# Moving the output share of four attention stages inside their pipeline, with other filler counts and a deeper last stage

## The diff under test

In the attention function `send` for the groups m = 0, 1 and 3 is issued by TensorE after `weigh_1` and ahead of the first `shift`, where it stood after the second half of `score` (for m = 2 it stays). In a1 the norms that prepare the batch two ahead come one group later on VectorE, and GpSimd's root for them comes after one more piece of its own work. Filler counts change: 92 to 54 at the start of b1, 27 to 40 in a2 behind its first flip, more at the end of most stages, and 48 new ones in the opening. In the router some small buffers get 128 rows, cleared first. In the ternary stage `gather` runs two tiles behind `rise` instead of one and ahead of `turn`, `store` three behind instead of two, and the norm of rows, the statistics and the roots near the stage's start change places.

```diff
--- before.py
+++ after.py
@@ -272,7 +272,7 @@
          "unit": 56}
 
 
-IDLE = {"a1": (20, 20, 8, 6), "a2": (27, 26, 11, 11), "b1": (92, 17, 11, 24), "b2": (34, 17, 11, 20)}
+IDLE = {"a1": (20, 20, 8, 6), "a2": (40, 26, 11, 11), "b1": (54, 17, 11, 24), "b2": (34, 17, 11, 20)}
 
 
 def attention(kit, tag, heads_d, masked, kv, scale, own, pre, affine=None, ctx_affine=None,
@@ -465,10 +465,10 @@
                 if not last:
                     low_kv(b + 1)
                     low_q(b + 1)
+                mask(pool, b, 2, 0)
+                mend(b, 1)
                 if entry and more and not last:
                     first_root(b + 2, 1)
-                mask(pool, b, 2, 0)
-                mend(b, 1)
                 mask(pool, b, 3, 0)
                 mend(b, 2)
                 if masked:
@@ -741,9 +741,9 @@
                         store(b - 1)
                     if entry and ahead and m == 0:
                         first_statistics(b + 2, 0, kit.xo)
-                    if entry and ahead and m == 1:
+                    if entry and ahead and m == 2:
                         first_norm(b + 2)
-                    if entry and ahead and m == 2:
+                    if entry and ahead and m == 3:
                         second_norm(b + 2)
                     if m == 2 and ahead:
                         back(b + 2)
@@ -914,6 +914,8 @@
                         score(b, m + 1, 0)
                     if not (first and m == 0):
                         weigh_1(b, m - 1)
+                    if m == 3 or m < 2 and not first:
+                        send(b, m - 2)
                     if first and m == 0:
                         warm(pe, kit, idle, counts[3])
                     shift(b, m, 0, more)
@@ -929,8 +931,6 @@
                         project_v(b, 1)
                     if m == 3 and not last:
                         project_v(b + 1, 0)
-                    if m == 3 or not first and m != 2:
-                        send(b, m - 2)
                     if m == 2 and not last:
                         project(b, m + 2)
                     shift(b, m, 1, more)
@@ -956,7 +956,7 @@
             send(B, -2)
             warm(pe, kit, ps_front[:, 0:P], 20 if d == 32 else 24)
             send(B, -1)
-            warm(pe, kit, ps_front[:, 0:P], 9)
+            warm(pe, kit, ps_front[:, 0:P], 14)
 
     fetch.end()
     for s_ in (set_up, set_up_v, rows_in):
@@ -982,7 +982,7 @@
     pieces = 8
     width = SLOT // pieces
     seen = 2 * TB
-    with ExitStack():
+    with ExitStack() as ctx:
         work = Space(nc, "open", [kit.slot_ranges[1][0], kit.slot_ranges[1][1]])
         gain = work.take("gain", [P, C])
         offset = work.take("offset", [P, C])
@@ -1011,6 +1011,7 @@
         def piece(k):
             return slice(k * width, (k + 1) * width)
 
+        idle = ctx.enter_context(nc.psum_tensor("open_idle", [P, P], F32))[:, :]
         with nc.Block() as block:
 
             @block.sync
@@ -1046,6 +1047,11 @@
                 for n, k in enumerate((3, 7)):
                     pool.wait_ge(varied.sem, varied.at(0, k))
                     pool.tensor_tensor(rstd[:, :], spread[:, :], kit.power[:, 0:seen], ALU.pow).then_inc(rooted.sem, 1)
+
+            @block.tensor
+            def _(pe):
+                pe.wait_ge(powered.sem, powered.at(0, 8))
+                warm(pe, kit, idle, 48)
 
             @block.scalar
             def _(act):
@@ -1372,7 +1378,7 @@
                 fall(u)
                 if u % FT == 2 and u + FT < total:
                     flip(u // FT + 1)
-            warm(pe, kit, ps_t[0][:, 0:P], 8 if final else 74)
+            warm(pe, kit, ps_t[0][:, 0:P], 14 if final else 74)
 
     fetch.end()
     rows_in.end(1)
@@ -1510,8 +1516,8 @@
         edge = [work.take(f"edge{k}", [P, CK]) for k in range(2)]
         highest = work.take("highest", [P, CK])
         tmp = [work.take(f"tmp{k}", [P, CK, E, E]) for k in range(2)]
-        gates_t = [work.take(f"gates_t{s}", [E, CHUNK]) for s in range(2)]
-        b2 = work.take("b2", [E, C])
+        gates_t = [work.take(f"gates_t{s}", [P, CHUNK]) for s in range(2)]
+        b2 = work.take("b2", [P, C])
         ps_y = ctx.enter_context(nc.psum_tensor(f"{tag}_ps_y", [P, CHUNK], F32))
         ps_s = ctx.enter_context(nc.psum_tensor(f"{tag}_ps_s", [P, CK, P], F32))
         ps_rank = ctx.enter_context(nc.psum_tensor(f"{tag}_ps_rank", [P, CK, P], F32))
@@ -1551,7 +1557,7 @@
         const_in.begin(1)
         for s_ in (*x_here, turned, taken, owed, added):
             s_.begin(1)
-        set_up.begin(2)
+        set_up.begin(5)
         varied.begin(3)
         rooted.begin(1)
         normed.begin(1)
@@ -1583,13 +1589,15 @@
         def _(sp):
             sp.dma_start(bias[:, :], dram["rb2"].broadcast_to([P, E])).then_inc(rows_in.sem, 16)
             sp.dma_start(kit.ctx_t[:, :], dram["ctx_t"]).then_inc(ctx_in.sem, 16)
-            sp.dma_start(b2[:, :], dram["b2"].rearrange("o (e c) -> (o e) c", e=E)).then_inc(const_in.sem, 16)
             for c in range(NCH):
                 fetch.load(sp, c)
                 n = 1 + c // 2
                 part = c % 2
                 sp.dma_start(routing.w_raw[n % 2][part][:, :],
                              dram[("w_up", "w_down")[part]][n * P:(n + 1) * P, :]).then_inc(w_here[n % 2][part].sem, 16)
+                if c == 0:
+                    sp.wait_ge(set_up.sem, set_up.at(0, 5))
+                    sp.dma_start(b2[0:E, :], dram["b2"].rearrange("o (e c) -> (o e) c", e=E)).then_inc(const_in.sem, 16)
             sp.wait_ge(ctx_in.sem, ctx_in.at(0, 1))
             sp.wait_ge(scattered.sem, scattered.at(0, TOP * NT))
             for n in range(2):
@@ -1613,6 +1621,9 @@
             root(0)
             pool.memset(routing.ones[:, :], 1.0).then_inc(set_up.sem, 1)
             pool.memset(before[:, 0, :], 0.0).then_inc(set_up.sem, 1)
+            pool.memset(b2[:, :], 0.0).then_inc(set_up.sem, 1)
+            for g in gates_t:
+                pool.memset(g[:, :], 0.0).then_inc(set_up.sem, 1)
             for c in range(NCH):
                 if c + 1 < NCH:
                     root(c + 1)
@@ -1634,9 +1645,10 @@
 
             def take_gates(c):
                 act.wait_ge(turned.sem, turned.at(c, 1))
+                act.wait_ge(set_up.sem, set_up.at(0, 5))
                 if c >= 2:
                     act.wait_ge(owed.sem, owed.at(c - 2, 1))
-                act.activation(gates_t[c % 2][:, :], ps_h[c % 2][0:E, :], ACT.Identity).then_inc(taken.sem, 1)
+                act.activation(gates_t[c % 2][0:E, :], ps_h[c % 2][0:E, :], ACT.Identity).then_inc(taken.sem, 1)
 
             flip_out(0)
             for c in range(NCH):
@@ -1877,6 +1889,7 @@
                     if c + 1 < NCH and f == 2:
                         flip(c + 1)
             turn_scores(NCH - 1)
+            pe.wait_ge(set_up.sem, set_up.at(0, 5))
             pe.wait_ge(const_in.sem, const_in.at(0, 1))
             turn_gates(0)
             turn_gates(1)
@@ -2287,7 +2300,7 @@
                     fall(n, q)
                     if q == 0 and more:
                         flip(n + 1)
-            warm(pe, kit, ps_t[:, 0, 0:P], 18)
+            warm(pe, kit, ps_t[:, 0, 0:P], 26)
 
     fetch.end()
     for s_ in (tallied, mapped, listed):
@@ -2605,6 +2618,7 @@
                 if t % 2 == 0 and 0 < t < NT - 2:
                     flip(t // 2 + 1)
                 gather(t, 1)
+            warm(pe, kit, ps_t[:, 0, 0:P], 5)
 
     fetch.end()
     for s_ in (rows_in, row_moved, planted, zeroed):
@@ -2906,7 +2920,7 @@
                         judge(c + 1)
                     if more and n == 7:
                         turn_scores(c + 1)
-            warm(pe, kit, ps_t[:, 0, 0:P], 8)
+            warm(pe, kit, ps_t[:, 0, 0:P], 13)
 
     fetch.end()
     for s_ in (varied, rooted, normed, flipped, shaped, cut, scored, judged, grown, gated, up, bent, hid_cut, down, stored):
@@ -3375,9 +3389,11 @@
             root(2)
             for n in range(NT):
                 even = n % 2 == 0
-                if even and n // 2 + 3 < pairs:
+                if even and n and n // 2 + 3 < pairs:
                     root(n // 2 + 3)
                 make_whole(n)
+                if n == 0:
+                    root(3)
                 if even and n // 2 + 2 < pairs:
                     rows_whole(n // 2 + 2)
 
@@ -3541,24 +3557,25 @@
             units(1)
             gauge(2)
             statistics(2)
-            norm(2)
             for n in range(NT):
                 even = n % 2 == 0
                 hide(n)
-                if even and n // 2 + 3 < pairs:
+                if n > 2:
+                    store(n - 3)
+                if even and n and n // 2 + 3 < pairs:
                     statistics(n // 2 + 3)
                 measure(n)
                 if n == 0:
                     plant(2)
+                    norm(2)
+                    statistics(3)
                 if even and n // 2 + 2 < pairs:
```

(15 more changed lines are left out.)

## What the kernel has to compute

```python
def _mha(x, y, ...):                      # layer 0, twice (a1: masked, y = x; a2: y = context), 16 heads of 32
    q, k, v = heads of _ln(x) @ wq, _ln(y) @ wk, _ln(y) @ wv
    a = softmax(q @ k.T * D ** -0.5)      # then masked where causal
    x_out = x + (a @ v).reshape(...) @ li1_w + li1_b
    ...
def _L1_xattn_ref(x, z, Wq, Wkv, Wo):     # b1, 16 heads of 16
    return (softmax(Q @ K.T * SCALE) @ V).reshape(B, xN, DIM) @ Wo.T
def _L2_xattn_ref(...):                   # b2, the same with biases
def _L3_ffn_ref(x, w_gate, w_up, w_down): # the last stage, "ternary"
    gate = silu(_bitlinear(x, w_gate)); up = _bitlinear(x, w_up)
    return _bitlinear(gate * up, w_down)  # activations rounded to 8 bits by row, weights to -1, 0, 1
```

## Where the time went without the edit

| | |
|---|---|
| median of 3 executions | 2549.1 us (2546.91 to 2553.36) |
| the profiled execution | 2541.39 us, span 2539.4 us |
| busy: TensorE (PE) / its weight loads (PEld) | 2267.7 us (89%) / 1762.9 us (69%) |
| busy: VectorE (DVE) / ScalarE (ACT) / GpSimd (POOL) | 1738.7 us (68%) / 1093.7 us (43%) / 644.6 us (25%) |
| granted TensorE clock, mean | 0.963 |

### One profiled run, no edit

The page is one execution under the profiler, slowest core; times in us unless marked ns, Lnnn a source line. Parts: engine busy times, 40 slices in busy tenths (PEclk is TensorE's granted clock), DMA queues, the critical chain, the costliest instruction groups (busy, mean ns, idle before and its releaser), DMA issues. The chain is left out here.

```text
span 2539.4 us, 50492 instructions
## 1 busy us (share of the span) xinstructions
PE 2267.7 (89%) x19245; PEld 1762.9 (69%) x19245; DVE 1738.7 (68%) x3228; ACT 1093.7 (43%) x1713; POOL 644.6 (25%) x719
## 2 busy tenths in 40 slices
PE   6999999999989988999998888999988888999866
PEld 4666678766569856999985544888864546888743
DVE  5677657566655566787737776677657775887776
ACT  3444445344435443666614443333334443221565
POOL 2333312122211143242123332000112221000257
PEclk9999999999999998999979999999999999999978
DMA  3111100000001132665410000000000000001000
GB/s 136 51 62 74 62 27 19 11 10 8 4 9 45 47 106 88 224 221 209 171 55 24 30 29 9 7 7 7 7 21 16 16 16 3 5 3 52 1 9 25
DMA packets 41910, 122.35 MB, mean 48 GB/s; under 512 B 5960, under 2 KB 21215, under 8 KB 33440
## 3 DMA queue, kind: packets, MB, share of 16 engines
q1 hardware_dynamic: 33168, 76.46, 8.7%
q0 software_dynamic: 8592, 43.85, 5.1%
HBM read 91.17 MB, written 29.10 MB: 47 GB/s over the span
## 5 line engine op out<-in xcount | busy, mean ns | idle before, releaser
L683 DVE TENSOR_REDUCE a_top<-a_ps_unit 128x4 f32<-128x1024 f32 x128 | 156.9, 1226 | 175.9 <-PE a_ps_unit L835 175.2
L552 ACT ACTIVATE b_probs<-b_ps_unit 128x1024 f32<-128x1024 f32 x128 | 131.3, 1026 | 279.7 <-PE b_ps_unit L853 278.9
L552 ACT ACTIVATE a_probs<-a_ps_unit 128x1024 f32<-128x1024 f32 x128 | 131.6, 1028 | 249.3 <-PE a_ps_unit L857 249.3
L683 DVE TENSOR_REDUCE b_top<-b_ps_unit 128x4 f32<-128x1024 f32 x128 | 157.0, 1226 | 106.3 <-PE b_ps_unit L835 106.1
L448 POOL TENSOR_TENSOR b_o_lo<-b_o_one,b_o_hi 128x256 fp32r<-128x256 f32 x64 | 46.5, 727 | 391.4 <-ACT b_o_hi L558 391.4
L853 PE MATMUL b_ps_unit<-b_qk 32*128 32x256 f32 x1024 | 92.4, 429 | 53.3 <-DVE b_top L683 37.0
L448 POOL TENSOR_TENSOR a_o_lo<-a_o_one,a_o_hi 128x256 fp32r<-128x256 f32 x64 | 47.3, 738 | 336.1 <-ACT a_o_hi L558 336.1
L853 PE MATMUL a_ps_unit<-a_qk 32*128 32x256 f32 x1024 | 91.8, 427 | 30.0 <-DVE a_top L683 18.3
L704 DVE RECIPROCAL a_o_one<-a_ps_out 128x256 f32<-128x256 f32 x64 | 111.9, 1749 | 8.1 <-PE a_ps_out L891 5.7
L129 PE MATMUL experts_ps_h<-experts_x_t_hi,w_hi 128*128 128x256 f32 x368 | 108.0, 293 | 8.9 <-DVE experts_x_t_lo L2183 8.9
L702 DVE RECIPROCAL b_o_one<-b_o_one 128x256 f32<-128x256 f32 x64 | 112.2, 1753 | 2.2
(11 more groups left out here) (553 smaller groups left out, 7627.7 us busy)
## 6 DMA issues: line engine op xcount, KB each, us to landing
regions<-a_zero SPq DMA_DIRECT2D x16, 1024.0 KB, 5.3
late_w_raw_up<-w_up SPq DMA_DIRECT2D x7, 1028.0 KB, 6.8
late_w_raw_down<-w_down SPq DMA_DIRECT2D x7, 1024.0 KB, 4.9
results<-experts_y_out SPq DMA_DIRECT2D x23, 256.0 KB, 4.1
raw<-w_f SPq DMA_DIRECT2D x32, 128.0 KB, 2.3
raw<-w_tree SPq DMA_DIRECT2D x16, 256.0 KB, 2.8
raw<-w_swiglu SPq DMA_DIRECT2D x16, 240.5 KB, 2.7
w_ternary<-w_ternary SPq DMA_DIRECT2D x1, 3072.0 KB, 12.1
```

Source lines behind the costliest of these rows:

```text
L552: act.activation(probs[t][:, :, :], ps_unit[:, :, S:2 * S], ACT.Exp, scale=scale).then_inc(exped.sem, 1)
L683: dve.tensor_reduce(top[:, i, :].rearrange("p (j r) -> p j r", r=32)[:, :, at_top], ps_unit[:, :, 0:S], AX.X, ALU.max).then_inc(maxed.sem, 1)
```

## Measured

Change in run time: -0.61%.

The change made the kernel faster: 2528.6 us median (2526.36 to 2534.4), against 2548.01 us (2544.34 to 2553.36) for the kernel before, timed beside it. The ratio is 0.9939, with a 95% interval of 0.9911 to 0.9966. The profiled execution after took 2534.4 us, the slowest of its four, with a span of 2532.1 us.

A forecast was written before the change was run, and what follows sets the result against it. In the attentions one chain was taken to set the pace: row products, maxima on VectorE, shifted scores, exponentials, row products again. 16 - 5 + 2 + 6 + 5 + 1 = 25 us less gave 2524 us; for overlap 2526 us, range 2513 to 2541.

The forecast's parts named there:

- The step on the output share in b1 and b2: Attentions b1 and b2: moving the output share ahead of the first shift gives 0.3 to 0.6 us per share, 16 us less.
- The step on a2: Attention a2: a share of 0.86 us overfills the 0.38 us gap ahead of the shift, so it loses 5 us.
- The step on a1: Attention a1: with longer projections and its norms spread better, it wins 2 us.
- The step on b1's start: Start of b1: 92 fillers end after the normed rows are ready, 54 end before; 6 us less.
- The step on the last stage: Ternary stage: with the gather two tiles behind it no longer waits for ScalarE's copy; VectorE nearly as loaded, 5 us less.
- The step on the other fillers and small moves: Fillers other than those at b1's start, and the small moves: together 1 us less.

## Review

### Why the time fell by 0.6%, and where the prediction went wrong

**The outcome was in the range, the main cause was not the one forecast.** The prediction said 2526 us, in a range of 2513 to 2541, and faster; 2528.6 us was measured. That the two are so close is luck: the prediction put 16 of its 25 us on moving the output share in b1 and b2, and 1 us on all the fillers but those at b1, and the measured cause is the reverse. The main cause is the fillers at the ends of stages (small products whose results nobody reads), which keep TensorE's clock from falling. With those alone, 5 to 8 more at each end, the kernel took 0.9932 of the time before (0.9911 to 0.9953). With all the filler counts changed and nothing else it took 2525.11 us, 0.9918 (0.9892 to 0.9945). With the fillers at the starts alone it was 0.9992 (0.9969 to 1.0014), and with the share alone 1.002 (0.9996 to 1.0043).

**How fillers at a stage's end save time.** At a seam, the place where one stage ends and the next begins, TensorE stood still until the next stage's code began: 0.9 to 1.0 us behind the attentions, 0.8 to 0.9 us behind the second feed-forward and swiglu, and 1.15 us behind the experts. Behind such a gap the granted clock often fell from 2.4 to 1.2 GHz. With the longer ends the gaps are 0.30 to 0.43 us. I read seven seams in each trace: behind a1, a2, the second feed-forward, the experts, b1, b2 and swiglu. In the five traces with the short ends, the first fillers of the next stage took more than 0.125 us each (at the full clock it is 0.117: 36 in 4.21 us) in 25 of 35 cases, behind the experts and b2 in every one. In the three traces with the long ends it was 1 of 21. The Trainium skill, in "TensorE: Matmul & The Clock Gate" under "What's actually happening", says that the default state is throttled and that activity releases the throttle; by that rule work without a result is worth issuing, and these traces agree.

Two more seams have other ends and are not in that count. Behind the tree the gap fell from 0.78 to 0.30 us, and the clock was full behind it in all eight traces. Behind the wide attention the gap stayed at 0.82 us or more with either end, and in all eight the clock was at its lower level within 3 us of the last stage's first filler. And the longer ends do two things at once, they add work and shorten the gap; no run parts the two.

**What the lower clock costs.** The granted clock is either half or full, so the time that an execution spends at the lower level is twice the shortfall of its mean clock, times its span. The kernel before was executed 52 times beside the experiments, in 2531.46 to 2560.18 us. By their mean clocks these executions spent 157 to 235 us at the lower level, and the two go together closely (correlation 0.99): an execution with 10 us more at the lower clock took 3.7 us longer. With the longer ends alone the time at the lower clock was 53 us less in the mean, which by this line, continued a little past its end, is worth 20 us, and the mean span was 16 us less. So the clock accounts for the whole of the gain. In single traces the time at the lower level was 188.2 us before, 226.3 with 54 fillers at b1 alone, 178.2 with the starts alone and 137.4 with the ends alone. The Trainium skill, in "TensorE: Matmul & The Clock Gate" under "Terms", puts the penalty at the throttled time times 1 less the clock's share, 0.5 here; the measured 0.37 is less and decides. That stages at the lower clock were in part limited by other engines would fit it, but no run tests that. Of the 137.4 us left with the longer ends, 62 lie behind b2, most of them in the last stage, and 41 between a2 and b1.

**What the other parts are worth at equal clock.** About that line the 52 executions scatter by only 1 us, where their spans scatter by 7. So each part can be judged at equal time at the lower clock, an estimate from the mean clock and span of each execution, with a 95% interval:

| changed alone | executions | against the kernel before, at equal clock |
|---|---|---|
| the output share | 12 | 0.6 us less (0.7 either way) |
| the last stage | 10 | 5.7 us less (0.7) |
| 54 fillers for 92 at b1 | 10 | 2.1 us less (0.7) |
| the fillers at the starts, those 54 included | 12 | 2.8 us less (0.7) |

**The step on the output share in b1 and b2: the place was right, the size not, and a2 took back what came of it.** The share is one group's part of the output projection; a batch has four groups of heads, and for three of them the share was moved ahead of the first shift, the product that follows the row maxima. The prediction took 0.3 to 0.6 us for each of 46 shares (the code moves 44), 16 us in all. From its first transposed maxima to the fillers at its end b1 took 2.5 us less with the share alone, and b2 5.9 us less in the whole change (269.6 to 263.7 us), so 8.4 us in place of 16. Groups 0 and 3 gave 0.24 to 0.51 us each. Group 1 gave nothing (8.09 to 8.15 us, and 8.20 to 8.15). The forecast read one group 0 and took it for all three. In group 1 four short transposes stand where 0 and 3 have a projection of V, so the share there had hardly made the shift late. In the kernel before, in b2:

```profile
1979.81 1.23 DVE L683 TENSOR_REDUCE b_top<-b_ps_unit 128x4 f32<-128x1024 f32 x1 [0.70 <-PE b_ps_unit L835]
...
1981.20 0.71 PE L853 MATMUL b_ps_unit<-b_qk 32*128 32x256 f32 x8
```

The maxima end at 1981.04 and the shift starts 0.16 us behind them, against 0.62 us in group 0.

**The step on a2 held.** A share of 0.86 us was forecast to overfill a smaller gap and to cost 5 us; the stage took 280.3 us in the whole change against 274.3, both at the full clock, so 6 us more. **The step on a1 was wrong in sign.** It said 2 us less. In the whole change the stage took 303.7 us, against 300.8 to 301.1 in three kernels without it that spent as long at the lower clock there, so some 3 us more. The share alone accounts for 0.8 us of that; the norms one group later are the likely rest, but no run isolates them. Together the share's effects in the four stages add up to 1.6 us less, and at equal clock the whole kernel with the share alone is 0.6 us faster: it is worth next to nothing.

Its median was above that of the kernel before because its 12 executions ran at a mean clock of 0.959 against 0.962. Whether the share brings that about is not shown. In its trace b2 spent 17.1 us at the lower clock, and in that of the whole change b1 spent 22.8; in the six traces without the moved share neither stage spent more than 3.4.

**The step on b1's start took the clock as given.** It said that 92 fillers are too many and that 54 give 6 us. From the end of the experts' last product to b1's first row maxima it took 34.0 to 35.7 us with 92 fillers at 1.2 GHz, 31.3 to 31.4 with 54 at 1.2 GHz, 31.1 with 92 at 2.4 GHz, and 30.8 with 54 at 2.4 GHz. So the number did cost 3 to 4 us where the clock was low, but a full clock heals the same delay, and the two gains don't add. The prediction divided 18.99 by 92, got 0.206 us, and didn't ask why one filler cost nearly twice as much as elsewhere (0.12 us: 9 in 1.11 us). That was the place where the profile before showed the main cause.

**The step on the last stage held.** It said 5 us; alone it gave 0.9977 (0.9959 to 0.9995), 2538.12 against 2543.53 us, and 5.7 us at equal clock. Of 25.2 us of waits for ScalarE's copy 2.2 were left. VectorE came in as a limit, as forecast, with 10.4 us of waits for its maxima; GpSimd was as busy.

**The step on the other fillers and small moves was the largest miss.** It put them at 1 us. The filler counts without any moved work gave 18 us by the medians, 2525.11 against 2543.53, most of it from the ends of stages.

**Where the whole change stands.** Its 0.9939 is no better than the filler counts alone (0.9918), and the two intervals overlap. In its profiled run the granted clock was 0.63 from 1560 to 1620 us, where before it was 0.97. That is across the seam behind b1, in the one long-end case of 21 that was slow, and part of why that run was the slowest of four. Nor were the router's cleared buffers tried alone; from the router's first product to the experts' first it took 119.7 us before and 120.4 after, and 118.6 to 123.7 in the other six traces.

### What to carry to other kernels

Divide the time of identical small products by their number all through the trace: where the quotient doubles, the engine is at its lower clock, and the idle gap ahead of that stretch is the place to look. Here each microsecond at the lower clock cost 0.37 us. Try fillers in the last microsecond of a stage, until the next stage's code begins, and count the seams that keep the full clock. Set the span of each execution against its mean granted clock before comparing kernels: here that took the scatter from 7 us to 1 us, and showed parts that the medians hid. Before moving work into a gap, read every group in which it moves, with the place that it leaves, for each position has its own gain.

### What was not expected of the hardware

A gap of 0.9 us at a stage's end was followed by the lower clock in 7 of 10 cases behind a1 and a2, and one of 0.34 us in none of 6. The difference between them is 5 fillers, 0.56 us of work. And the same kernel met different stretches at the lower clock from run to run: behind a2, three kernels that are identical up to there (the kernel before, the one with 54 fillers at b1, the one with the last stage changed) had 36 fillers take 6.4, 6.8 and 4.2 us. Fillers inside a stage's start act as well: behind the 27 of a2's start the clock fell for 7 to 10 us in all five traces that have them, and behind 40 in one of three, for 3 us.
